# Column-tiled products into a shifted residual stream, the bias as a weight row, and no feed-forward on the halo tile

## What was changed

The output projection and the feed-forward's output are each issued as two products of 64 columns, the one for the upper features writing one PSUM column further. Then the sum into the stream is one addition over 128 partitions and 129 columns; in each half the one column that is no token's is cleared once (`clear_gaps`), so that it adds zero. In the last layer the feed-forward's sum keeps two instructions. The bias `b2` is loaded as an 86th row below the last 85 rows of `W2`, and the last part of `hb` has ones in that row, so that the addition has no scalar. The halo tile, which only layer 0 has, gets no feed-forward (`fed` in place of `tile`); the counts of all feed-forward semaphores are less by one.

```diff
+            sp.dma_start(w2_sb[FROWS[2]:FROWS[2] + 1, layer % 2, 2, :], b2[layer:layer + 1, :]).then_inc(w2_in[layer % 2], 16)
...
+            def fed(u):
+                return u if u and u.half == 1 and u.n >= HALO_TILES else None
...
-                    def add_to_stream(source, t, done, scalar, op0):
+                    def stream(t):
+                        return xa[:, t * P:t * P + P + 1]
+
+                    def clear_gaps():
 
                         for h in range(2):
-                            dst = xa[rows(h), t * P + h:(t + 1) * P + h]
-                            last = nc.vector.scalar_tensor_tensor(out=dst, in0=source[rows(h), :], scalar=scalar[rows(h), :], in1=dst,
-                                                                  op0=op0, op1=ALU.add)
-                        last.then_inc(done, 1)
-
+                            gaps = bY[rows(h), :].rearrange("p (a c) -> p a c", a=2)[:, :, P * (1 - h):P * (1 - h) + 1]
+                            last = nc.vector.memset(gaps, 0.0)
+                        last.then_inc(gap_zero, 1)
...
+                    nc.vector.memset(hb[:, FK - 1, :], 1.0).then_inc(hb_ones, 1)
...
                     def ffn_add(v):
-                        after(dve, f2_y, v.n)
-                        after(dve, f1_mm, min(v.n + 1, N_TILES - 1))
-                        y2 = bY[:, P:2 * P]
...
-                        else:
-                            add_to_stream(y2, v.t, f2_res, par[:, v.layer, B_B2:B_B2 + 1], ALU.add)
+                        after(dve, f2_y, v.n - HALO_TILES)
+                        after(dve, f1_mm, min(v.n + 1, N_TILES - 1) - HALO_TILES)
+                        if v.layer < DEPTH - 1:
+                            nc.vector.tensor_tensor(stream(v.t), bY[:, Y2:Y2 + P + 1], stream(v.t), ALU.add).then_inc(f2_res, 1)
+                            return
+
+                        for h in range(2):
+                            dst = xa[rows(h), v.t * P + h:(v.t + 1) * P + h]
+                            last = nc.vector.tensor_tensor(dst, bY[rows(h), Y2 + h:Y2 + h + P], dst, ALU.add)
+                        last.then_inc(f2_res, 1)
...
                         else:
-                            for h in range(2):
-                                dst = xa[rows(h), u.t * P + h:(u.t + 1) * P + h]
-                                last = nc.vector.tensor_tensor(dst, bY[rows(h), 0:P], dst, ALU.add)
-                            last.then_inc(y_used, 1)
+                            nc.vector.tensor_tensor(stream(u.t), bY[:, 0:P + 1], stream(u.t), ALU.add).then_inc(y_used, 1)
...
                         for k in range(FK):
-                            last = nc.tensor.matmul(bY[:, P:2 * P], w2_sb[0:FROWS[k], u.layer % 2, k, :], hb[0:FROWS[k], k, :],
-                                                    start=(k == 0), stop=(k == FK - 1))
+                            n = FROWS[k] + (k == FK - 1)
+                            for h in range(2):
+                                last = nc.tensor.matmul(bY[rows(h), Y2 + h:Y2 + h + P], w2_sb[0:n, u.layer % 2, k, rows(h)], hb[0:n, k, :],
+                                                        start=(k == 0), stop=(k == FK - 1))
                         last.then_inc(f2_y, 1)
...
                         for c in range(4):
-                            last = nc.tensor.matmul(bY[:, 0:P], wo_sb[:, u.layer % 2, u.half * 4 + c, :], oT[:, u.slot, u.half, c, :],
-                                                    start=(u.half == 0 and c == 0), stop=(u.half == 1 and c == 3))
+                            for h in range(2):
+                                last = nc.tensor.matmul(bY[rows(h), h:h + P], wo_sb[:, u.layer % 2, u.half * 4 + c, rows(h)],
+                                                        oT[:, u.slot, u.half, c, :], start=(u.half == 0 and c == 0),
+                                                        stop=(u.half == 1 and c == 3))
                         if u.half == 1:
                             last.then_inc(y_mm, 1)
```

More of the change, by code:

```diff
@@ L62 @@
 C_ALL = C_MASK + 2 * UW
-B_VAL, B_GATE, B_G, B_B, B_B2, B_ALL = 0, FK, 2 * FK, 2 * FK + 1, 2 * FK + 2, 2 * FK + 3
+B_VAL, B_GATE, B_G, B_B, B_ALL = 0, FK, 2 * FK, 2 * FK + 1, 2 * FK + 2
 Unit = namedtuple("Unit", "g half n slot layer t")
@@ L72 @@
 LAST_LAG = 8
-N_LOADS = 2 + 2 * FK + 3
+N_LOADS = 2 + 2 * FK + 2
 PIECES = 6
@@ L288, in _ @@
                                               b1[:, off + k * P:off + k * P + FROWS[k]].rearrange("l p -> p l")))
-                        for at, src in ((B_G, ln_g), (B_B, ln_b), (B_B2, b2)):
+                        for at, src in ((B_G, ln_g), (B_B, ln_b)):
                             loads.append((par[:, :, at], src.rearrange("l p -> p l")))
@@ L305, in _ @@
                         pool.wait_ge(x_zero, 1)
+                        nc.gpsimd.memset(xa[0:64, LOCAL * P:LOCAL * P + 1], 0.0)
                         nc.gpsimd.memset(par[:, :, :], 0.0).then_inc(f_par, 1)
@@ L968, in program @@
             fin_mm, fin_add, fin_out = sem("fin_mm"), sem("fin_add"), sem("fin_out")
-            init, zeros = sem("init"), sem("zeros")
+            init, zeros, hb_ones, gap_zero = sem("init"), sem("zeros"), sem("hb_ones"), sem("gap_zero")
+            Y2 = 2 * P
             xs_high, xs_low = sem("xs_high"), sem("xs_low")
@@ L987, in program @@
             f2_norm, f2_tr, f2_xT = (sem(n) for n in ("f2_norm", "f2_tr", "f2_xT"))
-            f2_gate, f2_val, f2_gelu, f2_h, f2_y, f2_halo, f2_res = (
-                sem(n) for n in ("f2_gate", "f2_val", "f2_gelu", "f2_h", "f2_y", "f2_halo", "f2_res"))
+            f2_gate, f2_val, f2_gelu, f2_h, f2_y, f2_res = (
+                sem(n) for n in ("f2_gate", "f2_val", "f2_gelu", "f2_h", "f2_y", "f2_res"))
             bA, bT, bS, bX, bO, bY, bF = bank[0:2], bank[2], bank[3], bank[4], bank[5], bank[6], bank[7]
@@ L1035, in step @@
                                 if s == 9:
-                                    after(sp, f2_gate, final_unit(layer - 2) // 2)
-                                    after(sp, f2_val, final_unit(layer - 2) // 2)
+                                    after(sp, f2_gate, final_unit(layer - 2) // 2 - HALO_TILES)
+                                    after(sp, f2_val, final_unit(layer - 2) // 2 - HALO_TILES)
                                     load_w1(sp, layer)
@@ L1149, in gelu @@
                     def gelu(u):
-                        after(act, f2_gate, u.n)
-                        after(act, f2_h, u.n - 1)
+                        after(act, f2_gate, u.n - HALO_TILES)
+                        after(act, f2_h, u.n - HALO_TILES - 1)
                         for k in range(FK):
@@ L1199, in x_high @@
                         if u.layer > 0:
-                            after(act, f2_res, before(u.n))
+                            after(act, f2_res, before(u.n) - HALO_TILES)
                         for read in (q_mm, k_mm, v_mm):
@@ L1211, in xn_copy @@
                     def xn_copy(u):
-                        after(act, f2_tr, u.n)
-                        after(act, f2_gate, u.n - 1)
-                        after(act, f2_val, u.n - 1)
+                        after(act, f2_tr, u.n - HALO_TILES)
+                        after(act, f2_gate, u.n - HALO_TILES - 1)
+                        after(act, f2_val, u.n - HALO_TILES - 1)
                         nc.scalar.activation(xnT[:, :], bF[:, P:2 * P], ACT.Identity,
@@ L1232, in ffn_root @@
                     def ffn_root(u):
-                        after(act, f1_ve, u.n)
-                        after(act, f1_r0, u.n - 2)
+                        after(act, f1_ve, u.n - HALO_TILES)
+                        after(act, f1_r0, u.n - HALO_TILES - 2)
                         nc.scalar.activation(lv[:, u.slot, :], ve[:, u.slot, :], ACT.Ln).then_inc(f1_ln, 1)
-                        after(act, f1_ln, u.n)
-                        after(act, f1_r, u.n - 2)
+                        after(act, f1_ln, u.n - HALO_TILES)
+                        after(act, f1_r, u.n - HALO_TILES - 2)
                         nc.scalar.activation(v0[:, u.slot, :], lv[:, u.slot, :], ACT.Exp, scale=-0.5).then_inc(f1_r0, 1)
@@ L1282, in step @@
                         run(k_halo, at(1))
-                        run(exp_set, tile(at(8)))
+                        run(exp_set, fed(at(8)))
                         run(q_square, at(0))
@@ L1288, in step @@
                         run(q_copy, at(1))
-                        run(xn_copy, tile(at(7)))
+                        run(xn_copy, fed(at(7)))
                         run(p_copy, at(3))
@@ L1293, in step @@
                         run(qk_root, at(0))
-                        run(gelu_set, tile(at(7)))
+                        run(gelu_set, fed(at(7)))
                         run(v_copy, at(0))
-                        run(ffn_root, tile(at(6)))
-                        run(gelu, tile(at(7)))
+                        run(ffn_root, fed(at(6)))
+                        run(gelu, fed(at(7)))
```

(80 more changed lines are left out.)

26 lines of the change are left out of this document (12 added, 14 removed).

## The computation

```python
def shift_tokens(t):
    a, s = jnp.split(t, 2, -1)
    s = jnp.pad(s, ((0, 0), (1, 0), (0, 0)))[:, :-1]
    return jnp.concatenate([a, s], -1)

def ffn_layer(x, g, bln, W1, b1, W2, b2):
    mu = x.mean(-1, keepdims=True)
    var = ((x - mu) ** 2).mean(-1, keepdims=True)
    xn = (x - mu) / jnp.sqrt(var + 1e-05) * g + bln
    hg = xn @ W1 + b1
    a, gate = jnp.split(hg, 2, -1)
    return a * jax.nn.gelu(gate, approximate=False) @ W2 + b2

for i in range(DEPTH):                     # DEPTH = 6, D = 128, 16 heads of 64, window 32, FF = 341
    x = attn_layer(shift_tokens(x), Wqkv[i], q_scale[i], k_scale[i], Wo[i]) + x
    x = ffn_layer(shift_tokens(x), ln_g[i], ln_b[i], W1[i], b1[i], W2[i], b2[i]) + x
# x (2, 2048, 128); result: x + landmark_attention(norm(x)) + this(norm(x))
```

## Where the time went without the edit

| | |
|---|---|
| time, median of 3 | 676.83 us (676.69 to 677.97) |
| profiled execution, its own time | 675.62 us |
| its span, slowest core | 673.8 us (cores 669.9 to 673.8) |
| TensorE busy | 627.5 us, 93% |
| VectorE busy | 586.0 us, 87% |
| ScalarE busy | 549.2 us, 82% |
| GpSimd busy | 465.9 us, 69% |
| granted TensorE clock, mean of that core | 0.978 |

### One profiled run, no edit

The page is one execution under the profiler, slowest core; times in us unless marked ns, Lnnn a source line. Parts: engine busy times, 40 slices in busy tenths (PEclk is TensorE's granted clock), DMA queues, the critical chain, the costliest instruction groups (busy, mean ns, idle before and its releaser), DMA issues.

```text
span 673.8 us, 27001 instructions; the slowest of 8 cores (669.9 to 673.8 us)
## 1 busy us (share of the span) xinstructions
PE 627.5 (93%) x10297; PEld 523.9 (78%) x10297; DVE 586.0 (87%) x1486; ACT 549.2 (82%) x1170; POOL 465.9 (69%) x467
## 2 busy tenths in 40 slices
PE   3799998779999999999999999999999999999897
PEld 1467697467888888888888888888888888888686
DVE  5757275899999999999999999999999999999984
ACT  2614543677989999999999999999999999999766
POOL 2494001799977888888888888888888877777421
PEclk9969999999999999999999999999999999999999
DMA  7540001242343322443225332253322422222200
GB/s 184 72 133 2 3 4 41 75 110 65 110 113 96 96 66 64 110 145 96 65 65 144 111 95 65 65 152 103 96 65 66 127 65 65 66 65 69 60 6 16
DMA packets 42351, 54.20 MB, mean 80 GB/s; under 512 B 13044, under 2 KB 19954, under 8 KB 42226
## 3 DMA queue, kind: packets, MB, share of 16 engines
q1 hardware_dynamic: 42226, 52.50, 29.1%
HBM read 19.64 MB, written 0.33 MB: 30 GB/s over the span
## 4 chain that ended last, share of the span: by engine, by line
PE 55%; ACT 13%; issue 7%; DVE 2%; POOL 1%; ACTq 0%; DVEq 0%; POOLq 0%
PE psum L1670 7%; PE psum L1657 7%; PE psum L1579 6%; PE psum L1547 5%; PE psum L1538 5%; PE psum L1540 4%; PE psum L1539 4%; PE psum L1640 3%; PE psum L1554 3%; PE psum L1629 3%; ACT pT L1223 2%; PE psum L1617 2%; ACT L1161 2%; ACT ge L1153 2%; PE psum L1710 1%
## 5 line engine op out<-in xcount | busy, mean ns | idle before, releaser
L1076 POOL TENSOR_TENSOR qkn<-rc,r 128x512 f32<-128x512 f32 x62 | 64.7, 1044 | 45.2 <-DVE r L1461 45.2
L1538 PE MATMUL psum<-wqkv_hi,xs_hi 128*128 128x512 f32 x186 | 90.7, 488 | 2.8 <-POOL xs_lo L1118 1.4
L1110 POOL TENSOR_TENSOR rc<-rc,rs 128x512 f32<-128x512 f32 x62 | 79.3, 1280 | 11.2 <-DVE rs L1337 11.2
L1337 DVE TENSOR_TENSOR rc<-psum,tab 128x512 f32<-128x512 f32 x124 | 83.1, 670 | 3.7 <-ACT sq L1186 2.8
L1337 DVE TENSOR_TENSOR rs<-psum,tab 128x512 f32<-128x512 f32 x124 | 84.3, 680 | 0.0
L1579 PEld LDWEIGHTS psum<-kb,qb 64*32 64x32 f32 x3968 | 58.4, 107 | 27.5 <-issue 27.5
L1082 POOL TENSOR_TENSOR rc<-rc,rs 128x512 f32<-128x512 f32 x62 | 79.5, 1283 | 0.1
L1124 POOL TENSOR_TENSOR e<-e,rden 128x512 f32<-128x512 f32 x62 | 64.7, 1044 | 21.5 <-DVE rden L1428 21.5
L1407 DVE TENSOR_REDUCE ss<-sq 128x16 f32<-128x1024 f32 x62 | 75.0, 1209 | 0.0
L1540 PE MATMUL psum<-wqkv_hi,xs_lo 128*128 128x512 f32 x186 | 74.2, 399 | 0.0
L1539 PE MATMUL psum<-wqkv_lo,xs_hi 128*128 128x512 f32 x186 | 73.4, 395 | 0.0
(11 more groups left out here) (213 smaller groups left out, 1697.7 us busy)
## 6 DMA issues: line engine op xcount, KB each, us to landing
v<-vtok SPq DMA_DIRECT2D x186, 128.0 KB, 2.4
stage<-in_L_ffn_Wqkv SPq DMA_DIRECT2D x36, 256.0 KB, 3.9
v<-vtok SPq DMA_DIRECT2D x124, 64.0 KB, 2.0
wo_sb<-in_L_ffn_Wo SPq DMA_DIRECT2D x6, 512.0 KB, 6.2
w_sb<-in_L_ffn_W SPq DMA_DIRECT2D x6, 341.0 KB, 5.0
xtok<-in_hidden SPq DMA_DIRECT2D x1, 768.0 KB, 7.7
consts<-in_constants SPq DMA_DIRECT2D x1, 768.0 KB, 12.9
w_sb<-in_L_ffn_W SPq DMA_DIRECT2D x6, 128.0 KB
```

What stands on the lines that cost most here:

```text
L1110: nc.gpsimd.tensor_tensor(whole, whole, rs[:, u.half, 0, :, :, :].rearrange("p h f d -> p (h f d)"), ALU.add)\
L1337: last = nc.vector.tensor_tensor(out, by_head, tab[:, u.layer % 2, i, u.t:u.t + 1, :].rearrange("p t (f d) -> p t f d", f=2) .broadcast_to ...
L1538: nc.tensor.matmul(out_bank, xs_hi[:, u.slot, :], wqkv_hi[:, lb, c], start=True, stop=False)
```

## Expected

TensorE was taken to set the steady pace. From 676.8 us, +2.7 (feed-forward output), -3 (halo tile) and -1.5 (VectorE) gave 675.0, plus half a microsecond for leaving the tiles: 675.5 us, range 668 to 683.

## Timing with the edit

New time over old: 0.9954, so close to no change.

The kernel after takes 673.83 us (median; before, on the same chips, 676.76 us). The medians are over all runs, the ratio leaves out those that were slower at a lower granted clock: 0.9954, 95% interval 0.9939 to 0.9969, so faster by 3.1 us, between 2.1 and 4.1.

The account below looks back on a forecast made before the run.

Parts of the forecast that it names:

- The halo term: Halo tile: nine products and two transposes on TensorE go, -2.5 us, with small waits around them -3 us.
- in the steady stretch TensorE sets the pace: Steady pipeline: TensorE, busy 98.28 of 100 us, is the limit, so its costs or savings count nearly in full.
- The feed-forward's output: TensorE: column tiles between full-array products cost 0.09 us to enter, over 30 tiles +2.7 us, perhaps twice that.
- half a microsecond in all for leaving it: TensorE, feed-forward output: allowance for leaving the column-tiled form, taking the sum from 675.0 to 675.5 us.
- the worst case that I had named: TensorE: tiled form costs 0.2 us a feed-forward, pairs 15 ns more; +6 and +4 against -4, 683 us; slower 0.37.
- The attention's output: TensorE, output projection: a 64-column pair takes about 250 ns like one full product; 0 us, within 3 us over 62 units.
- -1.5 us for its relief: VectorE's sums: 0.69 us a tile less, over 20 us in all, nearly all hidden; -1.5 us where TensorE waits.
- the 3.2 us I charged: TensorE, feed-forward output: +2.7 us for entering the column-tiled form and half a microsecond for leaving it.

## Afterwards

### Why the prediction was right on the side and too small in size

I forecast 675.5 us, range 668 to 683, faster with 0.49; measured 673.83 us, ratio 0.9954 (0.9939 to 0.9969). The gain was 3.1 us where my sum had 1.3.

**The main cause.** The halo tile's feed-forward is no longer computed. With that alone the kernel took 673.3 us against 677.36 (ratio 0.9947, 0.9930 to 0.9963), all of the measured gain. In the trace the four steps where it stood (a step is the work on half a tile) fell from 32.68 to 30.38 us, and a single stall of 0.9 us, far down the pipeline, disappeared. Everything but the skip gave 675.8 against 676.99 us, ratio 0.9968 (0.9941 to 0.9995). Over the first 56 steps, compared trace with trace, it was 1.2 us shorter than the kernel before, 0.9 us of it the same stall.

**The halo term, right in kind.** I put it at -3 us, 2.5 of work and 0.5 of waits; in those four steps it measured -2.3 us alone, and -1.5 us on top of the column tiles and single sums, which shorten the same steps by 0.7 us without it. TensorE's work went, but in those steps it then waits for GpSimd's normalised q, up to 0.69 us.

**The step that failed: "in the steady stretch TensorE sets the pace".** I took it from its 98.28 us of 100 busy and charged every TensorE term nearly in full. In fact ScalarE limits the tiles in which it also rounds the next layer's weights, three of the five in each of layers 1 to 4: with half of that rounding left out, the pair of steps of such a tile fell from 16.63 to 16.42 us, while with the feed-forward's output full again, 0.29 us of TensorE work less in each tile, it stayed at 16.63. TensorE sets the pace elsewhere: in the last layer a pair went from 16.24 to 16.42 us with the change, and to 16.12 with the feed-forward's output full again. The profile before had ScalarE's limit: it was busy 95.96 us of 100 (300 to 400 us), and 1.5 of TensorE's 1.7 idle us there ended with ScalarE's copy of k (total, times, longest):

```profile
PE psum L1579 <- ACT kb L1230: 1.5, 4, 0.4
```

In one further tile of five a step waits for VectorE, as told below.

**The feed-forward's output, mis-sized.** I charged 0.09 us a tile for entering the column-tiled form, 2.7 us in all, and half a microsecond in all for leaving it. Entering did cost 0.09, but leaving cost 0.05 a tile, and three pairs of 64-column products took 0.81 us where three full products took 0.66: 0.29 us a tile. I had priced the full product from the attention's output at 250 ns (1.00 us for four, where the rows give 0.99), and this one ran at 220. Even the worst case that I had named, 0.2 us for entering and leaving and 15 ns a pair, makes 0.245 us a tile; and 15 ns over all 338 pairs would be 5 us, where I wrote 4. Over 30 tiles that is 8.7 us of slots, but the tiles that ScalarE limits show nothing of it, the one that VectorE holds back 0.10 us, and the first steps, where TensorE waits for GpSimd, next to nothing: with the full product back the kernel took 670.81 us, ratio to the kernel before 0.9920 (0.9894 to 0.9945), and its 56 steps were 3.1 us shorter than those of the kernel after. So the column-tiled feed-forward output costs time here.

**The attention's output.** I forecast no change within 0.05 us a unit (half a tile), a pair of 64-column products taking what one full product did. The pair was right (245 against 248 ns). What I missed is that it follows products of the same form: the switch moved by one group, and each unit gained 0.06 us. The Trainium skill, "TensorEngine Tiling (Array Packing)", Key Properties, says that different tiles work in parallel and that "Changing tiling mode (not just tile) drains the TensorE"; the trace agrees, with the 245 ns and with 0.09 us to enter and 0.05 to leave.

**VectorE.** I allowed -1.5 us for its relief. With the sums in two instructions again the 56 steps were only 0.56 us longer, though VectorE was busy 580 us in place of 564. Most of that stands in one step of every ten, which grew from 9.52 to 9.65 us: there the feed-forward's output waits for VectorE. Elsewhere VectorE was no limit.

**The stall.** I had no term for it: 0.9 us that belong to neither part's purpose. One VectorE instruction took 929 ns against a median of 154, once; it did so neither with the halo skip alone nor with everything but the skip, so it seems to hang on which instructions VectorE runs up to there. It ended 0.02 us behind a GpSimd product of 1.04 us that had started 0.13 us ahead of it; in the other steps it starts 0.16 us ahead of that product, and takes 0.15 us. So it was held until GpSimd's ended, as 42 other short VectorE instructions of that core were. Why it started 0.3 us late in that one step stays open.

The errors partly cancelled, and that the total came within 1.7 us is in part luck. TensorE's net cost, 0.17 us a tile or 5 us in all, was larger than the 3.2 us I charged, but little of it shows: the kernel after is 0.6 us longer over the 56 steps than the one with the halo skip alone. In a layer with rounding one tile of five pays it (16.24 to 16.42 us), the three that ScalarE limits became 0.06 us shorter and the one that VectorE holds back 0.09 us; no run separates what made them so. The halo term was too large, the -1.5 us for VectorE mostly did not come, and the stall was missing.

### What to carry to other kernels

Before pricing work on the busiest engine, look at the pace step by step: engines at 98%, 96% and 94% can each be the limit in different steps, and a term counts only in its own. Here column-tiled products were free where they stood beside products of the same form and cost a switch on both sides, and more in the products themselves, where they didn't, so move them together or leave them full. Work on which no result depends is the surest gain: look for it at the borders of a domain before changing the form of what is needed.

### What the runs showed of the hardware

- Two fp32 products of 64 stationary and 128 moving columns on the two column tiles took 245 ns, one full product 248 ns in the same place. Three pairs between full products took 0.81 us, three full ones 0.66 us.
- Going from full-array to column-tiled products cost 0.09 us, back 0.05 us.
- In the kernel after, ten steps took 82.85 to 82.91 us on all eight cores in three stretches, so differences of 0.1 us a layer could be read in the trace, where the timing's interval was 2 us wide.
- One VectorE instruction of 128x1 elements took 929 ns against a median of 154, at the same step on all eight cores, and not at all once the program was changed.
- In each of the seven traces 42 to 46 short VectorE instructions a core (median of their line under 0.45 us) took over 0.2 us more than that median, and every one of them ended 0.01 to 0.04 us after a GpSimd instruction ended.
- Halving the columns of the rounding copy on ScalarE (512 to 256) took it from 0.62 to 0.41 us only.
